# Perceiver block on one core: projecting the first pair's keys and values before the latents' queries

## The diff under test

TensorE turns four context tiles, does two banks of keys of the first batch row (which need only these tiles), turns the other four, and does the other keys and three banks of values; then come the turned latents, the last values, the queries and their turn. The loads follow: the key weights go between the fourth and the fifth context tile, and the value weights ahead of the query weights. The low part of the first key weights moves from GpSimd to VectorE. The five matmuls that only kept TensorE running (`keep_clock(5)`) are gone.

```diff
--- before.py
+++ after.py
@@ -94,9 +94,9 @@
 
 
 
-    order = [("ctx", t) for t in range(6)] + [("x", 0), ("ctx", 6), ("ctx", 7), ("Q", 0, 0), ("rows",)]
-    order += [("K", 0, 0, 0), ("QT", 0, 0)] + [("K", 0, 0, i) for i in range(1, 4)]
-    order += [("V", 0, 0, i) for i in range(4)]
+    order = [("ctx", t) for t in range(4)] + [("K", 0, 0, 0), ("rows",), ("K", 0, 0, 2)]
+    order += [("ctx", t) for t in range(4, 8)] + [("K", 0, 0, 1), ("K", 0, 0, 3)]
+    order += [("V", 0, 0, i) for i in range(3)] + [("x", 0), ("V", 0, 0, 3), ("Q", 0, 0), ("QT", 0, 0)]
 
     def spread(fill, counts):
 
@@ -398,12 +398,13 @@
                 sp.dma_start(dst, src).then_inc(d_st[i % STG], 16)
 
             for t, d in enumerate(d_ctx):
+                if t == 4:
+                    load_kv((0, 0), "k")
                 r = (t % 4) * P
                 sp.dma_start(ctx_in[:, t, :], ctx_4096[t // 4, r:r + P, :]).then_inc(d, 16)
-            load_kv((0, 0), "k")
+            load_kv((0, 0), "v")
             for k, d in enumerate(d_wq0):
                 sp.dma_start(wq_sb[:, k, :], WQ[0][k * P:(k + 1) * P, 0:8 * HD]).then_inc(d, 16)
-            load_kv((0, 0), "v")
             load_wo(0, 0)
             load_kv((0, 1))
             load_wq(0, 1)
@@ -479,10 +480,7 @@
             def turn_norm(layer):
                 for name in fills.get(f"x{layer}", []):
                     general(name)
-                if layer == 0:
-                    pe.wait_ge(ctx_hi_done, S // P)
-                    keep_clock(5)
-                elif layer == 4:
+                if layer == 4:
                     keep_clock(14)
                 pe.wait_ge(xn_done, layer + 1)
                 turn_x(("x", layer))
@@ -529,9 +527,9 @@
                 j, b = i // 2, i % 2
                 if i == 0:
                     split_ready(0, p, 0)
-                if p == 0 and i == 0:
-                    emptied(pe, ("ctx", 6))
-                    emptied(pe, ("ctx", 7))
+                if p == 0 and j == 0:
+                    for t in range(4 * b + 1, 4 * b + 4):
+                        emptied(pe, ("ctx", t))
                 a = take(("K", 0, p, i))
                 thrice(a[:, :], lambda n, k: (wk_hi, wk_lo)[n][:, k, j * HD:(j + 1) * HD],
                        lambda n, k: ctx_of(n, k, slice(b * S, (b + 1) * S))).then_inc(a_full, 1)
@@ -657,8 +655,8 @@
                 if u == 0:
                     emptied(pe, ("QT", layer, p))
                     if layer == 0:
-                        emptied(pe, ("K", 0, p, 2))
-                        emptied(pe, ("K", 0, p, 3))
+                        for i in range(4) if p == 0 else (2, 3):
+                            emptied(pe, ("K", 0, p, i))
                     else:
                         emptied(pe, ("KT", 1, p, 2))
                         emptied(pe, ("KT", 1, p, 3))
@@ -747,21 +745,23 @@
                     wo_sum(layer, p, range(4, 8))
 
 
-            for t in range(6):
+            for t in range(4):
                 ctx_tile(t)
-            turn_norm(0)
-            for t in range(6, 8):
-                ctx_tile(t)
-            queries(0, 0)
+            keys0(0, 0)
             pe.wait_ge(d_rows, 128)
             a = take(("rows",))
             pe.transpose(a[:, 0:50], rows[0:50, :], ident[0:50, 0:50]).then_inc(a_full, 1)
-            keys0(0, 0)
+            keys0(0, 2)
+            for t in range(4, 8):
+                ctx_tile(t)
+            keys0(0, 1)
+            keys0(0, 3)
+            for i in range(3):
+                by_token(("V", 0, 0, i), (wv_hi, wv_lo), 1)
+            turn_norm(0)
+            by_token(("V", 0, 0, 3), (wv_hi, wv_lo), 1)
+            queries(0, 0)
             turn_queries(0, 0)
-            for i in range(1, 4):
-                keys0(0, i)
-            for i in range(4):
-                by_token(("V", 0, 0, i), (wv_hi, wv_lo), 1)
             for p in range(NP):
                 cross(0, p)
 
@@ -1045,14 +1045,18 @@
             act.dma_start(csts[:, :].bitcast(U32), cst).then_inc(d_cst, 16)
             act.dma_start(xres[:, :], x.rearrange("b l d -> (b l) d")).then_inc(d_x, 16)
             for t in range(8):
+                if t == 3:
+                    split_hi(0, 0, "K")
+                elif t == 4:
+                    general(("K", 0, 0, 0))
+                    general(("K", 0, 0, 2))
                 full(act, ("ctx", t))
                 act.activation(ctx_hi[:, :, t * P:(t + 1) * P], bank(("ctx", t))[:, :]
                                .rearrange("p (k n) -> p k n", k=KT), ACT.Copy).then_inc(ctx_hi_done, 1)
-            split_hi(0, 0, "K")
+            split_hi(0, 0, "V")
+            for i in (1, 3):
+                general(("K", 0, 0, i))
             general(("Q", 0, 0))
-            split_hi(0, 0, "V")
-            for i in range(4):
-                general(("K", 0, 0, i))
             for p in range(NP):
                 split_hi(*splits[p + 1])
                 cross(0, p)
@@ -1148,8 +1152,10 @@
                 pool.dma_start(brow[r:r + n, :], a.rearrange("(a n) -> a n", a=n)).then_inc(d_rows, 16)
                 r += n
             link(pool.memset(sm(48, 8), -0.5))
+            pool.wait_ge(lo_done, 1)
+            split_lo(0, 0, "V")
             layer_norm(0)
-            for n in splits[:5]:
+            for n in splits[1:5]:
                 split_lo(*n)
             layer_norm(1)
             for name in fills["x1"]:
@@ -1376,21 +1382,23 @@
                 c = slice(t * P, (t + 1) * P)
                 dve.tensor_tensor(ctx_lo[:, :, c], bank(name)[:, :].rearrange("p (k n) -> p k n", k=KT),
                                   ctx_hi[:, :, c].bitcast(F32), ALU.subtract).then_inc(empties(name), 1)
-                if t == 2:
-                    dve.wait_ge(d_x, 16)
-                    stats()
-                elif t == 4:
-                    normalise(0)
-                elif t == 5:
-                    turned_x(0)
-            copy(("rows",), colw[:, 0:50], bank(("rows",))[:, 0:50])
-            emptied(dve, ("rows",))
-            link(dve.tensor_scalar(bqs[:, :], colw[:, 0:NH], SCALE, None, ALU.mult))
-            link(dve.scalar_tensor_tensor(out=qkw[:, :], in0=colw[:, 48:49], scalar=SCALE, in1=colw[:, 49:50],
-                                          op0=ALU.mult, op1=ALU.mult))
+                if t == 3:
+                    dve.wait_ge(hi_done, 1)
+                    dve.tensor_tensor(wk_lo[:, :, :], wk_in[:, :, :], wk_hi[:, :, :].bitcast(F32), ALU.subtract)\
+                       .then_inc(lo_done, 1)
+                    copy(("rows",), colw[:, 0:50], bank(("rows",))[:, 0:50])
+                    emptied(dve, ("rows",))
+                    link(dve.tensor_scalar(bqs[:, :], colw[:, 0:NH], SCALE, None, ALU.mult))
+                    link(dve.scalar_tensor_tensor(out=qkw[:, :], in0=colw[:, 48:49], scalar=SCALE, in1=colw[:, 49:50],
+                                                  op0=ALU.mult, op1=ALU.mult))
+            dve.wait_ge(d_x, 16)
+            stats()
+            normalise(0)
+            for i in range(3):
+                general(("V", 0, 0, i))
+            turned_x(0)
+            general(("V", 0, 0, 3))
             general(("QT", 0, 0))
-            for i in range(4):
-                general(("V", 0, 0, i))
             for p in range(NP):
                 cross(0, p)
             add_halves(0)
```

## The program it belongs to

```python
def _L0_xattn_ref(query, kv, Wq, bq, Wkv, bkv, Wo, bo):   # 32 query heads, 8 key/value heads of 128
    q = (query @ Wq + bq).reshape(B, L, NKV, G, HDIM)
    k_, v_ = jnp.split(kv @ Wkv + bkv, 2, axis=-1)
    k = k_.reshape(B, Lk, NKV, HDIM)
    v = v_.reshape(B, Lk, NKV, HDIM)
    scores = jnp.einsum('blkgd,bmkd->bkglm', q, k) * scale
    attn = jax.nn.softmax(scores, axis=-1)
    o = jnp.einsum('bkglm,bmkd->blkgd', attn, v).reshape(B, L, NHEAD * HDIM)
    return o @ Wo + bo
...
x = x + _L0_xattn_ref(_layernorm(x), ctx_4096, L0_xattn_Wq, L0_xattn_bq, L0_xattn_Wkv, L0_xattn_bkv, L0_xattn_Wo, L0_xattn_bo)
x = x + _L0_attn_ref(_layernorm(x), ...)    # gated unit with a top-k
x = x + _L0_ffn_ref(_layernorm(x), ...)
x = x + _L1_xattn_ref(_layernorm(x), ctx_4096, ...)
x = x + _L1_attn_ref(_layernorm(x), ...)
x = x + _L1_ffn_ref(_layernorm(x), ...)
```

## The kernel as it stood

| | before |
|---|---|
| time, median of 3 runs | 497.71 us (496.02 to 498.12) |
| span of the profiled execution | 494.6 us |
| TensorE matmul busy | 441.7 us (89%) |
| TensorE weight load busy | 331.2 us (67%) |
| VectorE busy | 233.4 us (47%) |
| ScalarE busy | 175.3 us (35%) |
| GpSimd busy | 78.9 us (16%) |
| chain that ended last | PE 67%, DVE 22%, DMA 4%, ACT 2% |
| first scores of pair 0 start | 40.81 us |

### Profiler output for the unedited kernel

The page is one execution under the profiler, slowest core; times in us unless marked ns, Lnnn a source line. Parts: engine busy times, 40 slices in busy tenths (PEclk is TensorE's granted clock), DMA queues, the critical chain, the costliest instruction groups (busy, mean ns, idle before and its releaser), DMA issues.

```text
span 494.6 us, 7397 instructions
## 1 busy us (share of the span) xinstructions
PE 441.7 (89%) x2856; PEld 331.2 (67%) x2856; DVE 233.4 (47%) x496; ACT 175.3 (35%) x517; POOL 78.9 (16%) x89
## 2 busy tenths in 40 slices
PE   6999999999999799999991039999999999999984
PEld 5596894795796676799990016577656866865652
DVE  4213232233133442899999962133542443643555
ACT  3312412322322434557672002136436326343020
POOL 4311011011012002214032001030133004000001
PEclk9999999999999899999997558999999999999998
DMA  8953302900930983045306000595646513040000
GB/s 302 365 204 114 142 1 85 342 2 1 313 112 5 340 250 119 3 122 154 125 6 235 14 2 0 172 357 195 234 121 225 188 52 119 2 170 1 0 1 11
DMA packets 40290, 64.37 MB, mean 130 GB/s; under 512 B 2398, under 2 KB 20990, under 8 KB 40256
## 3 DMA queue, kind: packets, MB, share of 16 engines
q1 hardware_dynamic: 39776, 63.64, 37.4%
q10 hardware_dynamic: 224, 0.23, 0.2%
q0 software_dynamic: 256, 0.04, 0.0%
HBM read 63.77 MB, written 0.13 MB: 129 GB/s over the span
## 4 chain that ended last, share of the span: by engine, by line
PE 67%; DVE 22%; DMA 4%; ACT 2%; issue 2%; SPq 1%; POOL 1%; POOLq 0%; DVEq 0%
PE bankA L520 28%; PE bankTO L697 6%; PE bankW L714 6%; DVE work L1428 5%; PE bankA L500 5%; DVE work L1414 5%; PE bankS L668 5%; PE bankTO L677 3%; DMA wq_sb<-in_L_attn_w_gate 2%; DMA wq_sb<-in_L_xattn_Wq 2%; DVE small L1416 2%; PE bankW L800 2%; PE bankA L614 2%; PE bankA L565 1%; PE bankTO L701 1%
## 5 line engine op out<-in xcount | busy, mean ns | idle before, releaser
L520 PE MATMUL bankA<-wv_hi,ctx_hi 128*128 128x256 f32 x256 | 74.7, 292 | 0.0
L520 PE MATMUL bankA<-wv_hi,ctx_lo 128*128 128x256 f32 x256 | 72.4, 283 | 0.0
L520 PE MATMUL bankA<-wv_lo,ctx_hi 128*128 128x256 f32 x256 | 72.4, 283 | 0.0
L520 PEld LDWEIGHTS bankA<-wv_hi,ctx_hi 128*128 128x128 f32 x256 | 49.0, 192 | 3.1 <-issue 2.6
L520 PEld LDWEIGHTS bankA<-wv_lo,ctx_hi 128*128 128x128 f32 x256 | 49.1, 192 | 0.6 <-issue 0.5
L520 PEld LDWEIGHTS bankA<-wv_hi,ctx_lo 128*128 128x128 f32 x256 | 49.0, 192 | 0.0
L946 ACT ACTIVATE knat<-bankA 128x128 f32<-128x128 f32 x64 | 16.9, 288 | 66.6 <-PE bankA L520 66.6
L1202 DVE COPY kv<-bankA 128x512 f32<-128x512 f32 (+1 forms) x22 | 14.8, 678 | 50.7 <-PE bankA L520 45.6
L520 PE MATMUL bankA<-wk_hi,ctx_hi 128*128 128x256 f32 x128 | 37.1, 290 | 0.0
L697 PE MATMUL bankTO<-work,kv 128*128 128x128 f32 x256 | 35.7, 283 | 1.0 <-ACT work L1018 0.8
L520 PE MATMUL bankA<-wk_lo,ctx_hi 128*128 128x256 f32 x128 | 36.2, 283 | 0.0
(11 more groups left out here) (229 smaller groups left out, 868.0 us busy)
## 6 DMA issues: line engine op xcount, KB each, us to landing
wo_sb<-in_L_xattn_Wo SPq DMA_DIRECT2D x8, 2048.0 KB, 9.0
wq_sb<-in_L_xattn_Wq SPq DMA_DIRECT2D x7, 2048.0 KB, 8.8
wk_in<-in_L_xattn_Wk SPq DMA_DIRECT2D x8, 512.0 KB, 7.3
wv_in<-in_L_xattn_Wv SPq DMA_DIRECT2D x8, 512.0 KB, 8.2
wq_sb<-in_L_ffn_w SPq DMA_DIRECT2D x12, 256.0 KB, 3.6
wq_sb<-in_L_attn_w_gate SPq DMA_DIRECT2D x10, 256.0 KB, 5.4
wq_sb<-in_L_attn_w_up SPq DMA_DIRECT2D x10, 256.0 KB, 6.1
wq_sb<-in_L_attn_w_down SPq DMA_DIRECT2D x10, 256.0 KB, 4.1
```

Source lines behind the costliest of these rows:

```text
L520: mm = pe.matmul(dst, st(a, k), mv(b, k), start=(k == 0 and n == 0), stop=(k == KT - 1 and n == 2))
```

## Expected

TensorE was taken to set the pace: scores 5.3 us later plus 2.6 us waiting for the next query weights sum to 7.9 us, less 0.6 for overlap, giving 505.0 us, likely between 500.5 and 508.5.

## Timing with the edit

Slower: a run takes 2.7% more time than it did.

The kernel after the change takes 509.95 us (median of 4, 508.63 to 512.54) against 497.56 us before (median of 4, 496.02 to 498.12) in the same comparison: ratio 1.0266, 95% interval 1.0231 to 1.0302, so 12.4 us slower by the medians and about 13 us by the ratio. The prediction was 505.0 us, between 500.5 and 508.5.

The account below looks back on a forecast made before the run.

Parts of the forecast that it names:

- Start of the keys: Ahead of the first keys: with the weight split, copy, subtraction and low half before it, K starts near 12.1 us, not 17.7.
- Duration of the first keys: First two banks of keys on TensorE: started near 12.1 us, they were to end near 17.7 us.
- Second half of the context: Last four context tiles, passing three banks behind a key copy with serial copies: next key near 22.1 us.
- Bare queries: Queries after the values, nothing beside them: 3.58 us, then copy, turn and scaled copies, some 2.8 us; scores near 46.1 us.
- Load of the next query weights: Next pair's weights, loaded only after the first queries at 43.5 us: 7 us alone, landing near 50.5, 2.6 us more.
- 0.6 us taken off for overlapping waits: Deduction from the 7.9 us sum of added waits, 0.6 us, for waits that overlap.
- The strongest way to the other side: Start to next weights: waits hide except the turn, earlier keys give back 3 us: 495 us; faster by over 0.5%: 0.06.

## Review

### Why the prediction was too low

The forecast was 7.3 us more; 12.4 us were measured. The direction and the four places of the loss were right: keys that start on the split of their weights, a pause at the second half of the context, queries with nothing beside them at the end, and a late load of the next pair's query weights. What failed is the price: every pause was priced by its length alone, and the matmuls behind it were taken at full rate.

The main cause of the measured slowdown is the place of the first queries behind the values: with the queries alone put back among the values the kernel took 501.23 us, 0.96% above the kernel before instead of 2.66%. There the second queries follow the scores without a wait and take 3.58 us; with the first queries last, TensorE stands 0.70 and 1.36 us between them and the scores and 3.14 us for the next weights, and the second queries take 5.16 us. The second cause is the front: with all eight context tiles and the five filling matmuls again ahead of the keys, and the queries left last, it took 506.46 us (1.79% above). With both undone it took 498.07 us, 0.22% above (interval 0.00 to 0.45%), so the rest of the change costs little or nothing.

1. **Start of the keys: right within 0.4 us, in part by luck.** It was put at 12.1 us, with the split of the weights directly behind ScalarE's work on the third context tile, at 8.04 us. The keys start at 12.53 us, released by VectorE's low half as forecast. But the split started only at 9.03 us, because the key weights landed at 9.00 us, a wait that the sum did not have; a shorter copy (0.49 us), a shorter low half (1.14 us against 1.3) and some slack in the sum made up for half of it.

2. **Duration of the first keys: the term that failed first.** The prediction gave two keys 5.6 us; they take 7.84 us with the small transpose between them (4.64 + 0.20 + 3.00). Of the missing 2.24 us, 1.66 are the slow first keys (4.64 against the 2.98 us of the kernel before): they run at half rate after TensorE stood 3.98 us. The other 0.58 us were missing from the sum itself: the trace of the kernel before has 2.98 us for one bank of keys at full rate, so two take 5.96, and the small transpose was left out. The starts of the matmuls show the half rate, in the timeline of the kernel after:

```profile
13.09 0.63 PE L518 MATMUL bankA<-ctx_lo,wk_hi 128*128 128x512 f32 x1
...
13.52 0.63 PE L518 MATMUL bankA<-ctx_hi,wk_lo 128*128 128x512 f32 x1
...
16.31 0.40 PE L518 MATMUL bankA<-ctx_hi,wk_hi 128*128 128x512 f32 x1
...
16.55 0.39 PE L518 MATMUL bankA<-ctx_lo,wk_hi 128*128 128x512 f32 x1
```

   They start 0.43 us apart at first and 0.24 us apart later. With 14 filling matmuls in the pause the same keys took 3.00 us while the same loads ran, so it is the pause; a second kernel with the same filling took 2.77 us. This trace has no record of the clock ahead of 16.07 us. In two other kernels with this front the granted clock of the stretch was 0.50, the 1.2 GHz level, and these keys took 4.34 us (after a pause of 3.80 us) and 5.46 us (after 4.45 us). The Trainium skill, "TensorE: Matmul & The Clock Gate", "Wait — 56ns, not 53.3ns?", gives 426.7 ns from start to start for 512 columns at 1.2 GHz; the trace agrees with 0.43 us.

3. **Second half of the context: right in length.** From the end of the second key to the next key 4.4 us were forecast and 4.37 us passed (20.36 to 24.73 us). It came later only by the two points above. The keys, turned latents and values behind it were put at 17.6 us and took 17.82 (24.73 to 42.55 us).

4. **Bare queries: right.** Between the end of the values and the first scores 6.4 us were forecast (3.58 + 2.8); 6.29 us passed (42.55 to 48.84 us).

5. **Load of the next query weights: mis-sized twice.** The load was put at 7 us alone, an estimate for which the rows before the change had only 9.7 us beside other loads; it took 7.75 us, and 8.57 and 8.61 us in two other kernels with the queries last. And the queries behind it were taken at 3.58 us, but run at first at 1.2 GHz after TensorE stood 3.14 us for the load: 5.16 us, granted clock 0.50. With the weights in a buffer of their own, loaded early, they took 3.58 us and the kernel 504.57 us, 1.2 points less. The prediction counted 2.6 us here; the trace has 3.41 + 1.58 = 4.99 us.

6. **0.6 us taken off for overlapping waits: right in size, by luck.** No waits overlap: the terms up to the second queries add up to 13.02 us, and the same matmuls are still 13.01 us late at 165 us. The span grew by 12.2 us because in the self-mixing block, at about 300 us, the clock came back at an earlier point of the work: the same 22 matmuls took 6.68 us instead of 8.31, in code that the change does not touch. Each side of this is one profiled execution.

The step that failed is thus the rate behind the pauses: TensorE's pauses were priced by their length alone, and the matmuls after them were taken from rows in which it had not paused. The path up to the end of the second queries was forecast 7.9 us longer and is 13.02 us longer, so 5.1 us were missing. The slow first keys (4.64 - 2.98 = 1.66 us) and the slow second queries (1.58 us) are 3.2 of them. The other 1.9 us are small sizes: 0.4 in the start of the keys, 0.8 in the lengths of keys and values, 0.8 in the wait for the load, less 0.1 in two terms that came out shorter. The change also dropped five filling matmuls, which the prediction read as a saving, without asking what they kept up; no run puts these five back alone, so their share is not shown.

The strongest way to the other side (split, copies and the second half of the context hidden under the keys, the next weights landed in about 5 us, 495 us in all) found nothing to stand on: TensorE stood 3.98 us ahead of the first keys, 4.37 us passed between the second and the next keys, and the weights took 7.75 us.

### What to carry to other kernels

Before moving a product to the end of a phase, ask what load waits for it: with one weight buffer, the products of this pair release the weights of the next, and the load (7.75 to 8.61 us here) must fit into the work that stands between them. Keep the short chain product, copy, turn, copy among long independent products, and price every new pause of TensorE twice, its length and the slower matmuls that can follow it (1.66 and 1.58 us here). When an earlier start runs into a later load, as with the filling matmuls here (1.51 us won, 510.69 us in the end), the gain can end at that load, so look for the next wait that does not move with it before counting it.

### What the runs showed of the hardware

The slow stretch does not fall on the same matmuls in every execution. Three kernels have the same front. Their pauses ahead of the first keys were 3.98, 4.45 and 3.80 us, and these keys took 4.64, 5.46 and 4.34 us. The pause in the context tiles was 1.62 us in the first and 1.61 us in the second, and the 96 matmuls behind it took 14.36 and 15.70 us. In the kernel with only the front undone the slow stretch came behind two short pauses (0.70 and 1.36 us), on the four matmuls of the scores, which took 3.31 us instead of 1.98. The granted clock was 0.50 between 46 and 48 us and back at 1.00 when the second queries ran, behind a pause of 2.63 us; they took 3.65 us:

```profile
46.00:48.00 2.00, 2.00 (x4) 0.55 (x2) 0.69 (x1) 0.30 (x1) 2.00 (x2) 0.50 1.02 418
...
50.00:52.00 2.00, 0.73 (x4) 0.34 (x6) 0.00 (x0) 0.18 (x2) 0.00 (x0) 1.00 0.91 274
```

The Trainium skill, "TensorE: Matmul & The Clock Gate", "What's actually happening", calls the number of slow matmuls variable from run to run; these traces agree, with 4.34 to 5.46 us for the same 12 matmuls.
